# Layer 0 attention: four score banks and three one-bank slots for the maxima

**Profiler page.** The page is one execution under the profiler, slowest core; times in us unless marked ns, Lnnn a source line. Parts: engine busy times, 40 slices in busy tenths (PEclk is TensorE's granted clock), DMA queues, the critical chain, the costliest instruction groups (busy, mean ns, idle before and its releaser), DMA issues.

```text
span 462.4 us, 11824 instructions
## 1 busy us (share of the span) xinstructions
PE 409.1 (88%) x4719; PEld 204.4 (44%) x4720; DVE 341.0 (74%) x591; ACT 271.3 (59%) x611; POOL 212.5 (46%) x315
## 2 busy tenths in 40 slices
PE   1788779999899988999998897998898999999996
PEld 0355222323333242433323234544654775577875
DVE  4867967888898898988875775698876666776641
ACT  1647367688788878887877751456633333336330
POOL 3005250625533146784303129279856646596220
PEclk9999578999999999999999998999998999999999
DMA  8472044060613002030000023022021102210000
GB/s 258 130 229 66 13 136 139 19 228 1 230 39 78 3 17 65 1 79 1 2 3 3 0 104 125 1 104 105 26 92 69 71 26 92 82 60 26 4 24 26
DMA packets 19355, 32.11 MB, mean 69 GB/s; under 512 B 2704, under 2 KB 7376, under 8 KB 18980
## 3 DMA queue, kind: packets, MB, share of 16 engines
q1 hardware_dynamic: 19300, 31.35, 21.1%
HBM read 13.32 MB, written 8.06 MB: 46 GB/s over the span
## 4 chain that ended last, share of the span: by engine, by line
PE 52%; ACT 14%; DVE 12%; POOL 8%; issue 6%; DMA 5%; SPq 2%; ACTq 0%; DVEq 0%; POOLq 0%
PE PS L774 11%; ACT prob L1586 11%; PE PS L756 8%; PE PS L1005 5%; DVE pmax L1231 4%; POOL qr L1731 3%; PE PS L625 2%; PE PS L978 2%; DMA turned<-by_sin 2%; PE PS L965 2%; DMA q_op<-mrow 2%; PE PS L892 2%; PE PS L692 2%; SPq L515 2%; PE PS L947 2%
## 5 line engine op out<-in xcount | busy, mean ns | idle before, releaser
L1231 DVE TENSOR_REDUCE pmax<-PS 128x8 f32<-128x1024 f32 x144 | 170.8, 1221 | 37.9 <-PE PS L640 22.6
L1586 ACT ACTIVATE prob<-PS 128x512 f32<-128x512 f32 (+1 forms) x320 | 156.3, 562 | 52.8 <-PE PS L756 52.7
L756 PE MATMUL PS<-q_op,k_op 55*128 55x512 bf16 (+3 forms) x384 | 98.6, 336 | 15.9 <-ACT prob L1586 8.3
L1744 POOL TENSOR_SCALAR_AFFINE_SELECT prob<-prob 128x512 f32<-128x512 f32 x64 | 40.1, 638 | 134.7 <-ACT prob L1586 134.6
L625 PE MATMUL PS<-k_op,q_op 52*128 52x512 bf16 (+3 forms) x384 | 86.7, 341 | 6.4 <-DVE pmax L1231 4.9
L774 PE MATMUL PS<-prob,vaug 128*16 128x512 f32 (+3 forms) x768 | 79.6, 502 | 2.3 <-POOL prob L1744 1.8
L756 PEld LDWEIGHTS PS<-q_op,k_op 55*128 55x128 bf16 x384 | 27.9, 95 | 102.6 <-ACT prob L1586 83.7
L1789 POOL TENSOR_TENSOR xn<-state,c_sb 128x512 f32<-128x512 f32 x28 | 29.2, 1044 | 38.0 <-DVE state L1424 28.6
L1731 POOL TENSOR_TENSOR qr<-qr,turned 128x512 f32<-128x512 f32 x32 | 43.0, 1364 | 5.5 <-DMA turned<-by_sin 5.5
L1606 ACT COPY vk<-PS 128x512 f32<-128x512 f32 x16 | 9.4, 586 | 50.4 <-PE PS L903 50.4
L892 PE MATMUL PS<-xnT,w_sb 128*128 128x512 f32 x60 | 31.8, 627 | 4.0 <-DVE by_sin L1258 4.0
(11 more groups left out here) (196 smaller groups left out, 612.0 us busy)
## 6 DMA issues: line engine op xcount, KB each, us to landing
turned<-by_sin SPq DMA_DIRECT2D x80, 128.0 KB, 2.0
k_op<-k_scr SPq DMA_DIRECT2D x14, 220.0 KB
q_op<-q_scr SPq DMA_DIRECT2D x14, 208.0 KB
c_sb<-const_dram SPq DMA_DIRECT2D x1, 2060.0 KB, 7.3
w_sb<-w_dram SPq DMA_DIRECT2D x1, 1876.0 KB, 8.8
q_scr<-part_a SPq DMA_DIRECT2D x6, 256.0 KB, 3.4
k_scr<-part_a SPq DMA_DIRECT2D x6, 256.0 KB, 3.7
q_scr<-part_b SPq DMA_DIRECT2D x6, 256.0 KB, 3.4
```

The costliest lines, as they stand in the source:

```text
L756: last = mm(PS[:, ST_AT[s, h] % ST_BANKS, at:at + nn], k_op[rows, slot, h // 2, P * j:P * j + P], q_op[rows, slot, h // 2, P * i0:P * i0 + ...
L1231: vec.tensor_reduce(pmax[:, of_pair, at:at + TPS], both.rearrange("p a (b c) -> p a b c", c=P), AX.X, ALU.max).then_inc(done, 1)
L1586: sca.activation(prob[:, s % P_SLOTS, h, 0:UNIT_W[u]], PS[:, k % ST_BANKS, 0:UNIT_W[u]], ACT.Exp).then_inc(s_read, 1)
L1744: po.affine_select(out=blk, in_=blk, compare_op=ALU.is_ge, fill=0.0, base=0, pattern=[[0, GH], [1, P]], channel_multiplier=-1).then_inc(s_ ...
```

**Timings so far.**

- three runs: 461.84, 464.63, 464.73 us (median 464.63)
- profiled execution: 464.16 us, span 462.4 us
- TensorE, VectorE busy: 409.1 us, 341.0 us
- ScalarE, GpSimd busy: 271.3 us, 212.5 us
- reductions for maxima (L1231): 144 of 1221 ns, 170.8 us; idle before them 37.9 us
- exponentials (L1586): 320 of 562 ns, 156.3 us; idle before them 52.8 us
- scores (L756), scores for maxima (L625): 98.6 us, 86.7 us

**Reference program.**

```
att = einsum('bhtd,bhsd->bhts', q, k) / sqrt(D)       # H = 16, D = 8, T = 1024
att = att + alibi_causal_mask(T, H)                   # slope per head, -inf above the diagonal
att = softmax(att, axis=-1)
y   = einsum('bhts,bhsd->bhtd', att, v)               # then W_proj; layer 0 adds a ternary FFN
```

**Modification.** Scores get four banks instead of three. Items get three slots of one bank instead of two slots of two. A maximum item now covers one head, not a pair, so there are 288 reductions of 128x512 instead of 144 of 128x1024; the mask products of one head now follow each other in one row half. A plan fixes which items stand after which of the four scores of a step. All turns of maxima move from the score banks into item slots. The preparation and the projections that use these slots are cut into halves likewise.

```diff
-NMAX = NR * PAIRS
-MAX_OF = [(p, r) for rs in (range(NR0), range(NR0, NR)) for p in range(PAIRS) for r in rs]
+NMAX = 2 * NR * PAIRS
+MAX_OF = [(p, r, odd) for rs in (range(NR0), range(NR0, NR)) for p in range(PAIRS) for r in rs for odd in (1, 0)]
-ST_BANKS = 3
+ST_BANKS = 4
+SLOTS = 3
...
+def pairs_through(s):
+    turned = 1 + sum(at <= s for at in TURNS)
+    return min(NR * PAIRS * len(GROUPS), min(FIRST_ITEMS + ITEM_RATE * (s + 1), SOON + LATER_RATE * s) - 2 * PAIRS - turned)
...
+def plan():
...
+    for s in range(NSTEP):
+        mine = stream[2 * pairs_through(s - 1):2 * pairs_through(s)]
+        alone = ([("turn", *TURNS[s])] if s in TURNS else []) + TAIL.get(s, [])
+        middle, end = alone[:(len(alone) + 1) // 2], alone[(len(alone) + 1) // 2:]
+        each = [(len(mine) + GH - 1 - h) // GH for h in range(GH)] if len(mine) > GH else [1] * len(mine) + [0] * (GH - len(mine))
+        at = [sum(each[:h]) for h in range(GH + 1)]
+        parts = [mine[at[h]:at[h + 1]] + {1: middle, 3: end}.get(h, []) for h in range(GH)]
...
-            def scores_beside(s, heads, k):
-                for odd in (1, 0):
-                    scores(s, [heads[1 - odd]])
-                    if odd:
-                        used(pe, k - 2)
-                        max_ready(k)
-                    for t in range(len(ROUNDS[MAX_OF[ITEMS[k][2]][1]])):
-                        last = max_piece(k, t, odd)
-                max_done(k, last)
+            def maximum(k):
+                _, n, u = ITEMS[k]
+                slot, bank = n % OP_SLOTS, 4 + k % SLOTS
+                pair, r, odd = MAX_OF[u]
+                rows = rows_of(odd, MAX_K)
+                for t, (i, j, nb, at) in enumerate(ROUNDS[r]):
+                    last = mm(PS[:, bank, P * at:P * (at + nb)], q_op[rows, slot, pair, P * i:P * i + P],
+                              k_op[rows, slot, pair, P * j:P * (j + nb)], start=(t == 0), stop=(not OWN[r]),
+                              skip_group_check=True)
...
+                    for h in range(2):
+                        first = HALF * h
+                        last = mm(ps[:, cols, first:], (ident_b if h == odd else crossed_b)[rows, :],
+                                  causal_b[rows, h:h + 1, first:].broadcast_to([HALF, len(own), P - first]),
+                                  start=False, stop=(h == 1), skip_group_check=True)
+                return last
...
             for s in range(NSTEP + 1):
-                beside = items_of_step(s) if s < NSTEP else ()
...
+                if s < NSTEP:
+                    for h in range(GH):
+                        scores(s, [h])
+                        for k in BESIDE[s][h]:
+                            item(k)
+                        if h == 1:
+                            for name in BETWEEN.get(s, []):
+                                between(name)
                 if s:
                     pv(s - 1)
...
-                    vec.tensor_reduce(pmax[:, of_pair, at:at + TPS],
-                                      both.rearrange("p a (b c) -> p a b c", c=P), AX.X, ALU.max).then_inc(done, 1)
+                    vec.tensor_reduce(pmax[:, 2 * pair + odd, at:at + TPS],
+                                      ps.rearrange("p (b c) -> p b c", c=P), AX.X, ALU.max).then_inc(done, 1)
```

More of the change, by code:

```diff
@@ L122 @@
 SOON, LATER_RATE = 27, 2
[L127 to L135, removed]
+TURNS = {2: (0, 1), NSTEP - NU: (len(GROUPS) - 1, 1)}
+for _n in range(1, len(GROUPS)):
+    TURNS[NU * _n - 5] = (_n, 0)
+    if _n < len(GROUPS) - 1:
+        TURNS[NU * _n + 1] = (_n, 1)
+TAIL = {70: [("back", 0, 0)], 71: [("back", 1, 0)], 74: [("xn1T", 0, 0)], 75: [("p1", 0, 0), ("p1", 0, 1)],
+        76: [("xn1T", 1, 0), ("p1", 0, 2), ("p1", 0, 3)], 77: [("p1", 0, 4), ("p1", 0, 5)],
+        78: [("p1", 0, 6), ("p1", 0, 7)], 79: [("p1", 0, 8), ("p1", 0, 9)]}
+BETWEEN = {NSTEP - NU: [("proj", 1, 0)]}
 for _s, *_x in [(19, ("xn2T", 0, 0)), (22, ("xn2T", 0, 1)), (29, ("xn2T", 1, 0)), (32, ("xn2T", 1, 1)),
@@ new lines, in plan @@
+def plan():
+    stream = [("max", n, u) for n in range(len(GROUPS)) for u in range(NMAX)]
+    first, at_turn = stream[:2 * pairs_through(-1)], 2 * (NR0 * PAIRS + 2)
+    items = [("prep", 0, v) for v in range(4)] + first[0:2] + [("prep", 0, v) for v in (4, 5)] + first[2:4]
+    items += [("prep", 0, v) for v in (6, 7)] + first[4:at_turn] + [("turn", 0, 0)] + first[at_turn:]
+    steps, start = [range(0, len(items))], len(items)
+    beside = []
+    for s in range(NSTEP):
[5 more added lines that the diff above has]
+        parts = [mine[at[h]:at[h + 1]] + {1: middle, 3: end}.get(h, []) for h in range(GH)]
+        beside.append([])
+        for part in parts:
+            beside[-1].append(range(len(items), len(items) + len(part)))
+            items += part
+        steps.append(range(start, len(items)))
+        start = len(items)
+    return items, steps, beside
@@ L158 @@
+ITEMS, STEPS, BESIDE = plan()
 UB_FROM = 1 + max(k for k, (kind, _, _) in enumerate(ITEMS) if kind == "prep")
-ITEM_AT_TURN = ITEMS.index(("turn", 0, 0))
+TURN_AT = {(n, u): k for k, (kind, n, u) in enumerate(ITEMS) if kind == "turn"}
 P1_AT = {u: k for k, (kind, n, u) in enumerate(ITEMS) if kind == "p1"}
 ITEM_AT = {(kind, n): k for k, (kind, n, u) in enumerate(ITEMS) if u == 0}
-LAST_MAX = {(n, u >= NR0 * PAIRS): k for k, (kind, n, u) in enumerate(ITEMS)
-            if kind == "max" and u in (NR0 * PAIRS - 1, NMAX - 1)}
+LAST_MAX = {(n, u >= 2 * NR0 * PAIRS): k for k, (kind, n, u) in enumerate(ITEMS)
+            if kind == "max" and u in (2 * NR0 * PAIRS - 1, NMAX - 1)}
@@ L168 @@
     TRI.append((TRI[-1] if TRI else 0) + sum(i0 == j for j, i0, _ in UNITS[_s % NU][1]))
-PACED = [k for k, (kind, _, _) in enumerate(ITEMS) if kind in ("prep", "max", "turn")]
 def items_of_step(s):
[L176 to L181, removed]
+    return STEPS[s + 1]
 def step_of(k):
@@ L328, in build @@
         s_item = sem("s_item")
-        s_used = [sem(f"s_used{i}") for i in range(2)]
+        s_used = [sem(f"s_used{i}") for i in range(SLOTS)]
         s_rmax, s_split, s_mpart = sem("s_rmax"), sem("s_split"), sem("s_mpart")
@@ L359, in build @@
         UB += [(name, i) for i in SECOND for name in "qk"] + [("v", i) for i in SECOND]
-        UB_EARLY = ITEM_AT_TURN - UB_FROM
+        UB_EARLY = (TURN_AT[0, 0] - UB_FROM) // 2
         UB_AT = {n: k for k, n in enumerate(UB)}
         def used(engine, k):
-            engine.wait_ge(s_used[k % 2], k // 2 + 1)
+            engine.wait_ge(s_used[k % SLOTS], k // SLOTS + 1)
         def st_read(engine, name):
@@ L370, in maxima_turned @@
         def maxima_turned(engine, n, half):
[L371 to L374, removed]
+            used(engine, TURN_AT[n, half])
         def all_used(engine, n):
-            for parity in range(2):
-                engine.wait_ge(s_used[parity], (n - parity + 1) // 2)
+            for slot in range(SLOTS):
+                engine.wait_ge(s_used[slot], (n - slot + SLOTS - 1) // SLOTS)
         def part_of(m, a):
@@ L546, in turn_halves @@
                     else:
-                        used(sp, P1_AT[m // 2])
+                        used(sp, P1_AT[m])
                     if n >= TURN_SLOTS:
@@ L609, in max_ready @@
                 slot = n % OP_SLOTS
-                pair, r = MAX_OF[u]
+                pair, r, _ = MAX_OF[u]
                 if n == 0 and r == 0:
                     for w_, it in enumerate(ITEMS):
-                        if it[0] == "prep" and it[2] // 2 == pair:
+                        if it[0] == "prep" and it[2] // 4 == pair:
                             used(pe, w_)
@@ L616, in max_ready @@
                     pe.wait_ge(s_op[slot], OP_EACH * (n // OP_SLOTS + (slot > 0)))
-            def max_piece(k, t, odd):
+            def maximum(k):
                 _, n, u = ITEMS[k]
-                slot, ring = n % OP_SLOTS, 3 + 2 * (k % 2)
-                pair, r = MAX_OF[u]
-                i, j, nb, at = ROUNDS[r][t]
+                slot, bank = n % OP_SLOTS, 4 + k % SLOTS
+                pair, r, odd = MAX_OF[u]
                 rows = rows_of(odd, MAX_K)
-                return mm(PS[:, ring + odd, P * at:P * (at + nb)], q_op[rows, slot, pair, P * i:P * i + P],
-                          k_op[rows, slot, pair, P * j:P * (j + nb)], start=(t == 0), stop=(not OWN[r]),
-                          skip_group_check=True)
@@ L629, in max_done @@
[L629 to L632, removed]
+                for t, (i, j, nb, at) in enumerate(ROUNDS[r]):
+                    last = mm(PS[:, bank, P * at:P * (at + nb)], q_op[rows, slot, pair, P * i:P * i + P],
+                              k_op[rows, slot, pair, P * j:P * (j + nb)], start=(t == 0), stop=(not OWN[r]),
+                              skip_group_check=True)
+                own = OWN[r]
@@ L633, in max_done @@
                 if own:
                     cols = slice(own[0], own[-1] + 1, max(1, own[-1] - own[0]))
```

(104 more changed lines are left out.)

**Predicted.** With ScalarE out of the ring, VectorE was the bound: 21 us idle between 80 and 230 us, less 8, at most 13 could go. Taking 8 us there and 2 from the last ten steps gave 454 us, between 443 and 466.

**Effect.** The kernel now needs 0.96% more time.

| | before | after |
|---|---|---|
| median of 17 runs each | 464.73 us | 469.53 us |
| range | 461.67 to 468.42 us | 466.19 to 473.14 us |
| profiled execution, span | 462.4 us | 471.4 us |
| TensorE, VectorE busy | 409.1, 341.0 us | 424.9, 350.1 us |

The ratio of after to before is 1.0096 (95% interval 1.0072 to 1.0121): the change made the kernel 1% slower, and the time lies above the range that was forecast. The profiled execution of the kernel after was the longest of its 17 (473.14 us), so its span lies further from that of before than the medians do. Ratios leave out the slow runs, those over 1.5% above the fastest of their kernel, and so are not just quotients of the medians.

What follows compares the result with a forecast made beforehand.

Steps and rivals of the forecast that it cites:

- the sum: Whole kernel: 8 us gained between 80 and 230 us plus 2 us from the last ten attention steps, giving 454 us.
- the masks would overlap less: Attention steps: masks in succession in one row half overlap less; TensorE keeps about 2.1 us a step with them.
- The ring: Attention steps: value product, score, first exponential and waiting score chain to 2.5 us; four banks take ScalarE out.
- The step from idle time to gain: 80 to 230 us: VectorE idle 21 us, less 8 leaves at most 13; 8 us taken as gain.
- The price of a single reduction: VectorE: one reduction of 512 takes 0.60 us in a row, so a pair costs 1.20 instead of 1.13.
- Its share in this stretch: 80 to 230 us: about 8 of the 10 us that costlier reductions add over 144 pairs fall here.
- The rival of the forecast: VectorE: reductions of 512 hold 0.68 us, 35 us more, 27 between 80 and 230; 471 us; slower by over 1%: 0.13.
- Two microseconds from the last ten steps: Last ten attention steps, where no maxima run: 2 us saved.

**Why the prediction was wrong.**

**The main cause was outside the sum.** The forecast counted only the attention steps and put the stretch ahead of them at nothing. In the kernel before, that stretch lasts until the first exponential at 44.92 us; the steps follow, the last of them from 277.5 us, so they do not lie from roughly 55 to 255 us as was said of the profile before. In the stretch ahead 12 pairs of maxima are made, most of them beside projections, with no score next to them. Before, the two heads of a pair lay in different row halves of TensorE and ran side by side: both took 0.39 us, as long as one. The change puts a head, half a unit of projections, then the other head and the other half; a pair with its unit went from 1.39 to 1.90 us (some 0.3 for the second product, 0.2 for the cut unit), and TensorE had little idle time there to take it up: from 30 to 45 us it was busy for 13.8 us before and for all 15 after. With only this order put into the kernel before, the first exponential came 3.8 us later and the kernel took 468.76 us against 464.09 (ratio 1.0084, 1.0048 to 1.0120). With only this order taken out of the changed kernel it took 463.44 us, a ratio to before of 0.9966 (0.9919 to 1.0012), against 469.53 and 1.0096 with it. So this order makes nearly the whole of the measured loss. Of the 15.5 us between the forecast of 454 and the 469.53 measured, some 5 are this loss; the other 10 are a gain that did not come, and the rest of this section is about it.

The Trainium skill, page "TensorE: Matmul & The Clock Gate", section "Part 3: Packing small matmuls — row/col tiling", says that matmuls in different row groups run concurrently. The trace of the kernel before agrees: two products in different halves took 0.39 us together, and one by itself takes 0.39 us in the kernel after.

**The forecast had said that the masks would overlap less; it had not asked what becomes of the products themselves where no score stands between them.** In the steps a score of the other half still fills the place (in the kernel after a score and a product for a maximum both start at 193.31 us); ahead of them nothing does.

**The ring was closed again, through VectorE.** The forecast took the pace of a step from a ring: the last of four scores needs the bank of the first, which ScalarE must have read, as there are three banks. It said that with four banks ScalarE leaves this ring. TensorE's wait for exponentials did fall from 63.0 to 35.2 us between 80 and 230 us. But the change puts four maxima in a step into three slots, so the fourth waits for the reduction of the first, just as the fourth score had waited for the first exponential. TensorE's waits for reductions rose from 5.7 to 24.8 us, the chain of waits shows the reduction of 0.70 us in the place of the exponential of 0.61, and the period stayed at 2.50 us. The two pair slots before had no such ring: two pairs, two slots.

**The step from idle time to gain failed.** Between 80 and 230 us VectorE was idle for 21 us; the forecast took off 8 for the costlier reductions and booked 8 of the remaining 13 as gain. The 50 middle steps of 80 (20 to 70) took 137.1 us before and 136.8 after, where some 7 us of the 8 forecast for 150 us should have shown (8 x 137 / 150). The price of a single reduction was right (0.60 us forecast, 0.60 measured), and so was its place: VectorE's load. Its share in this stretch was a little high: 101 of the 144 pairs were reduced there, so 7 of the 10 us and not 8; the rival below uses the same share. VectorE is busy for 28.0 and 26.5 of 30 us after (170 to 230 us), and still not full, while the other engines wait for it. With each reduction reading only half of its columns the same steps took 126.4 us, so the reductions, four times 0.60 us a step, set the pace, and other limits lie only about 0.2 us a step behind (10.4 / 50). That run shortens the wait of the ring too. With the value product cut in two, so that half of it lies between a maximum and the next use of its slot, the wait fell to 9.5 us and the steps to 133.8: by this the ring is worth 3 of the 10 us. That the other 7 are the sheer length of the reductions is an estimate, if the two add up.

**The fourth score bank was not worth its place.** With three score banks and four slots the middle steps took 134.6 us and the kernel 463.85 us, 5.7 less than the change as it stood; 2.2 of that lie in the 50 middle steps. Where the rest lies is not settled. With this and the pairs ahead of the steps put back the kernel took 461.07 us, 0.6% less than before (ratio 0.9940, 0.9915 to 0.9965).

**Two microseconds from the last ten steps**, in which no maxima run, were forecast and did not come: from the first exponential of step 70 to that of step 79 it took 29.8 us before and 29.8 us again with the pairs ahead of the steps put back and the four score banks kept, both at a full clock.

**The rival of the forecast** (a reduction of 512 that holds VectorE for its full 0.68 us, 471 us) came near the time by luck, for a reason that was not there: 12 in a row took 7.27 us, 0.60 us each after the first.

**What to carry to other kernels.**

When an item is cut in two, ask what its halves shared: here a pair of heads was what let two row halves of TensorE work at once, and it was lost wherever no other work of the opposite half stood beside it. Four scores over three banks, and then four maxima over three slots, both gave 2.50 us a step in the chains read here, though the ring ran through ScalarE first and through VectorE then. So count the uses of every pool in a step before a bank is moved from one to the other. Price the stretch ahead of the steady state too: 12 pairs there cost 3.8 us, and the 50 middle steps gained 0.3.

The Trainium skill, page "Perfetto Trace Analysis", section "Optimization Strategy", reads a gap that repeats on the engine that should be full as a possible want of buffers. The wait for reductions agrees, since a fourth slot took it from 24.8 us to some 2. But the slot's bank came from the scores, the wait for exponentials rose from 35.2 to 56.5 us, and the 50 steps gained only 2.2 of 136.8 us: here the wait was no measure of what moving the bank would bring.

**What the runs showed of the hardware.**

A reduction of 128x512 from PSUM shows 0.68 us by itself and 0.60 in a row; one of 128x256 shows 0.42 and 0.33. In a row the 256 further elements cost 0.27 us, about 1.04 ns each, and what is left of either is some 0.07 us. The mean of one in the profile, 0.68, overstates the cost in a row by 0.08 us.

The granted clock differs between executions with the same instructions. Ahead of step 0 the changed kernel and the one with the value product in two parts run the same program; from 15 to 30 us their rows are, the first the changed kernel's:

```profile
15.00:30.00 15.00, 11.78 (x48) 4.34 (x48) 11.09 (x25) 8.19 (x16) 0.00 (x0) 0.89 0.64 210
```
```profile
15.00:30.00 15.00, 12.08 (x65) 5.34 (x63) 11.49 (x27) 9.76 (x19) 0.00 (x0) 1.00 0.67 222
```

A mean of 0.89 is a stretch at 1.2 GHz among 2.4 GHz; TensorE was busy for 11.8 of these 15 us, and for 12.1 in the other. The first exponential came at 51.39 us in the one and at 48.73 in the other, 2.7 us apart with the same program. So of the 6.5 us between the profiles of before and after, 3.8 are the order, by the runs at a full clock, and the rest came with that stretch. From step 70 to the end the traces without any such stretch took 210.5 and 210.9 us, those with one 211.8 and 213.0, those with two 214.6 to 214.8. By these figures such stretches move a single profile by 2.7 us ahead of the steps and by up to 4 us from step 70 on, against 4.8 us between the medians of before and after, which is why the parts at a full clock and the medians were compared here.
